# A three-stage deformable convolution on one core: one stage's loop written out, tiles placed elsewhere, small loads moved in their queue

## The chip, the core and the metric

The kernel runs on one core of one Trainium2 chip. Such a core has five engines with queues of their own: TensorE (PE in the rows; its weight loads are PEld), VectorE (DVE), ScalarE (ACT), GpSimd (POOL) and SyncE (SP), which here only issues transfers. Sixteen DMA engines move the data between device memory and the on-chip memory. Engines wait for each other on semaphores. The metric is the device time of one execution in microseconds; less is better.

## What is computed

The input x has 4 images of 64 x 64 pixels and 256 channels, coarse has 4 x 32 x 32 x 256. Cut to what matters, the reference is:

```python
def reference(x, coarse, attend_w, select_w, offset_w, om_w, om_b, dcn_w, dcn_b):
    fine = group_norm(x)                                    # 32 groups of 8 channels, over the image
    coarse_up = image_resize(coarse, (4, 64, 64, 256), "bilinear")
    attn = sigmoid(conv1x1(mean(fine, axis=(1, 2)), attend_w))
    fine_cal = conv1x1(fine * (attn + 1.0), select_w)
    align = conv1x1(concat([fine_cal, coarse_up * 2.0]), offset_w)
    om = conv3x3(align, om_w) + om_b                        # 216 channels: 8 groups x 9 taps x (y, x, mask)
    offsets, mask = om[..., :144], sigmoid(om[..., 144:])
    # for each pixel, group and tap: coarse_up at the shifted place, bilinear, times the mask
    sampled = deformable_gather(coarse_up, offsets, mask)   # 9 taps x 256 channels
    return x + relu(einsum("bhwkc,kcf->bhwf", sampled, dcn_w) + dcn_b) + fine_cal
```

## The kernel before

The work goes through three stages, and each engine has a program of its own for each of them.

The **first stage** (`statistics_and_weights`) loads x in 32 tiles of 512 pixels (`chunk`, four buffers). For each of them TensorE turns channels to the front (`turn_x`, L333), ScalarE copies the result out of TensorE's accumulators and stores it to device memory (`xt`, three buffers; L364, L366), and VectorE counts statistics (L447). Between the tiles TensorE multiplies the weights of the two convolutions into one (42 products, `merge`, L273), one product ahead of the first tile and six to each group of four tiles; VectorE splits each product into a high and a low part (L459, L462). Products 30 to 41 need sums of rows of the weights, which GpSimd makes (L406 to L410). SyncE's queue has, in this order, the identity, `offset_w`, the nine taps of `om_w` (L238), four tiles of x (L240), two small tables, and the other tiles in a loop (L247). GpSimd's queue has the rims and rows of coarse, `select_w`, the bias in 28 pieces (L397) and coordinates (L400); behind these issues it zeroes borders and makes the sums of rows. TensorE turns the rims after the eighth tile and rows of coarse after the twelfth (`turn_rims`, `turn_rows`); ScalarE scales the bias after the twelfth (L375).

The **second stage** (`offsets_and_calibration`) goes over the same 32 tiles as 4 batches (images) of 8 steps. It begins with the products of the coarse image's rims (`rim_products` on TensorE, L756, 12 of them in two banks by turns; `keep_rims` on ScalarE, L867, copies them out), then the means and variances over groups (L490, L495) and the gate. In each step TensorE calibrates a tile (L741), convolves the fine image (L798) and, a part per step, the coarse one (L772), and every second step turns rows of coarse (L731); ScalarE copies results out and makes the high parts of the fine rows (`keep_fine`, L862); VectorE mixes rows, makes the low parts (L1028), upsamples (L1067, L1088) and adds it all up (L1104 to L1113); SyncE loads x back and stores the offsets, GpSimd stores the rest. On each engine `loop` writes batch 0 out, runs batches 1 and 2 in a loop of two turns, and writes batch 3 out. On-chip memory of the first stage is used again here, in the order in which tiles are declared. So `inputs_stored` waits until the statistics are counted and the tiles of x are stored; SyncE, ScalarE, GpSimd and VectorE call it near the start of their programs.

The **third stage** (`sample_and_project`) weights and samples the coarse image in windows and projects it, in 64 strips.

Of the kernel before, what the change touches and what calls it, by code (L numbers as in the profile page):

```python
# [13 lines left out]
B, H, W, C = 4, 64, 64, 256  # L14
HC = H // 2
NG, NK = 8, 9
# [3 lines left out]
CH = C // 128  # L20
HP = H + 2
# [18 lines left out]
f32r = mybir.dt.float32r  # L40
# [125 lines left out]
def statistics_and_weights(nc, block, sem, lasting, x, coarse, attend_w, select_w, om_w, om_b, offset_w, ident_d, gmean_d, coords_d, ident, tables, held, xt_d,  # L166
# [9 lines left out]
    with ExitStack() as ctx:  # L176
# [55 lines left out]
        @block.sync  # L232
        def _(sp):
            sp.dma_start(ident[:], ident_d).then_inc(w_loaded, 16)
            sp.dma_start(ow[:], offset_w.rearrange("(i p) m -> p i m", p=128)).then_inc(w_loaded, 16)
            by_tap = om_w.rearrange("u v (m p) o -> (u v) p m o", p=128)
            for k in range(NK):
                sp.dma_start(omw[:, k], by_tap[k]).then_inc(tap_loaded[k], 16)  # L238
            for n in range(NBUF):
                sp.dma_start(chunk[n][:], x_v[n]).then_inc(x_loaded[n], 16)  # L240
            sp.dma_start(gmean, gmean_d).then_inc(consts, 16)
            sp.dma_start(att, attend_w.rearrange("(h p) f -> p h f", p=128)).then_inc(consts, 16)
            with sp.Fori(1, NS // NBUF) as m:
                for i in range(NBUF):

                    sp.wait_ge(x_turned, 2 * (NBUF * m + i - NBUF + 1))
                    sp.dma_start(chunk[i][:], x_v[bass.ds(NBUF * m + i, 1)].rearrange("o p t c -> (o p) t c")  # L247
                                 ).then_inc(x_loaded[i], 16)
# [132 lines left out]

        @block.gpsimd
        def _(pool):
            columns = coarse.rearrange("b h w c -> (b h) w c")
            for e in range(2):
                pool.dma_start(early.rim_raw[:, e], columns[:, (HC - 1) * e]).then_inc(early.rims_loaded, 16)
            pixels = coarse.rearrange("b h w c -> (b h w) c")
            pool.dma_start(early.first_row, pixels[0:HC]).then_inc(early.loaded, 16)
            for t in range(2):
                pool.dma_start(early.cs[:, t], pixels[HC + 128 * t:HC + 128 * t + 128]).then_inc(early.loaded, 16)  # L390
            pool.dma_start(early.sel[:], select_w.rearrange("(h p) f -> p h f", p=128)).then_inc(early.loaded, 16)
            with nc.allow_non_contiguous_dma(reason="216 bias values, once"):
                for k, t in ((k, t) for k in range(NK) for t in range(3)):
                    at, step = (2 * k + t, 2 * NK) if t < 2 else (2 * GK + k, NK)
                    for c, first, m in bias_pieces(TAPC * k + NG * t):
                        src = bass.AP(tensor=om_b.tensor, offset=at + step * first, ap=[[step, m], [1, 1]])
                        pool.dma_start(early.omb[c % OMC:c % OMC + m, c // OMC:c // OMC + 1], src).then_inc(early.loaded, 16)  # L397
            by_row = coords_d.rearrange("(j r c) n -> r j c n", j=BLK, r=4)
            for r in range(4):
                pool.dma_start(coords[32 * r:32 * r + 32], by_row[r]).then_inc(coords_loaded, 16)  # L400
            for t in cT[0] + cT[1]:
                nc.gpsimd.memset(t[:, :, :, CP:CP + 2].bitcast(f32), 0.0).then_inc(early.padded, 1)
            row = lambda dy: omw[:, 3 * dy:3 * dy + 3]
            for k in range(NK):
                pool.wait_ge(tap_loaded[k], 16)
            nc.gpsimd.tensor_tensor(mid[:, 1], row(0), row(2), ALU.add).then_inc(row_sums, 1)  # L406
            pool.wait_ge(row_sums, 1)
            nc.gpsimd.tensor_tensor(mid[:, 0], mid[:, 1], row(1), ALU.add).then_inc(row_sums, 1)
            pool.wait_ge(row_sums, 2)
            nc.gpsimd.tensor_tensor(mid[:, 1], mid[:, 1], row(1), ALU.subtract).then_inc(row_sums, 1)  # L410
# [136 lines left out]
def offsets_and_calibration(nc, block, sem, ended, counted, turned_stored, early, gate, xt_d, coarse, cpad, wf, wc, scale, shift, om_d, r_d, flag, shared, strip, tables):  # L547
# [12 lines left out]
    with ExitStack() as ctx:  # L560
# [4 lines left out]
        r = sb("r", [128, CH, 512])  # L565
        slab = [sb(f"slab{i}", [128, CH, 10, HP]) for i in range(2)]
        mix = [sb(f"mix{i}", [128, CH, 4, HP]) for i in range(2)]
        fine = [[sb(f"fine{i}_{q}", [128, 4, CH, 4, HP], f32r) for q in range(2)] for i in range(2)]
        z = sb("z", [OMC, 3, 2, NRING, VW])
        rim = sb("rim", [OMC, 6, 2, B * HC + 1])  # L570
        part = sb("part", [OMC, 2, 2, 4, VW])
        omT = [shared[0:OMC, 1024 * i:1024 * (i + 1)].rearrange("p (o y x) -> p o y x", o=2, y=8) for i in range(2)]
        ext = sb("ext", [OMC, 2, NS])
# [60 lines left out]
        def loop(e, batch, between=lambda: None):  # L634

            batch(0)
            between()
            with e.Fori(1, B - 1) as b:
                batch(b)
            batch(B - 1)  # L640


        def entered(e):
# [3 lines left out]
        def inputs_stored(e):  # L647
            e.wait_ge(*counted)
            for stored, value in turned_stored:
                e.wait_ge(stored, value)  # L650
# [71 lines left out]
        def _(pe):  # L722
# [96 lines left out]
            def batch(b):  # L819
                for n in range(SB):  # L820
# [12 lines left out]
                        pe.wait_ge(strip.sems["om_loaded"], 16 * OM_LOADS)  # L833
                        strip.turn_offsets(tb).then_inc(strip.sems["batched"], 1)
                    convolve(g, n, 1)
            loop(pe, batch)

            pe.wait_ge(s["flagged"], 1)
            pe.wait_ge(strip.sems["tb_out"], 1)
# [4 lines left out]
        @block.scalar  # L844
        def _(act):
            entered(act)
            inputs_stored(act)
            def keep_slab(g, i):
                if known(g):
                    w(act, "mixed", 4 * (g - 1))  # L850
# [61 lines left out]
            keep_groups(0, 0, 1, range(0, 1))  # L912
            keep_slab(1, 1)
            keep_groups(0, 0, 1, range(1, 2))
            keep_fine(0, 0)
            keep_groups(0, 0, 1, range(2, 3))
            split_coarse(1, 1)
# [2 lines left out]
            def batch(b):  # L920
                for n in range(SB):
# [9 lines left out]
                        act.wait_ge(strip.sems["tb_out"], 1)  # L931
                        strip.sigmoid().then_inc(strip.sems["masked"], 1)
                    keep_fine(g + 1, n + 1)
            loop(act, batch, lambda: pad_columns(act, cpad, s["rows_padded"], s["padded"]))
            act.wait_ge(s["padded"], 16 * 2)

        @block.gpsimd
        def _(pool):
            entered(pool)
            inputs_stored(pool)  # L940

            for t in slab:
                nc.gpsimd.memset(t[:], 0.0).then_inc(s["cleared"], 1)
            nc.gpsimd.memset(rim[:, :, :, B * HC], 0.0).then_inc(s["cleared"], 1)

            def store_r(g, i):
                if known(g):
                    w(pool, "r_done", 2 * (g + 1))
                    pool.dma_start(r_d.rearrange("(h p) x -> p h x", p=128)[:, :, bass.ds(RPAD + 512 * g, 512)], r[:]
                                   ).then_inc(r_stored, 16)  # L950

            store_r(0, 0)
            store_r(1, 1)

            def batch(b):
                for n in range(SB):
                    g = b * SB + n
                    store_r(g + 2, n + 2)
            loop(pool, batch)
            pool.wait_ge(r_stored, 16 * NS)  # L960

        @block.vector
        def _(dve):
# [152 lines left out]

            gate.variances(dve)
            gate.scales(dve)
            inputs_stored(dve)
            normalise(0, 0, 0)  # L1120
            dve.wait_ge(s["cleared"], CLEARED)
            add_x(0, 0)
# [8 lines left out]
            def batch(b):  # L1131
                for n in range(SB):
# [14 lines left out]
                    if prepares(g):  # L1147
# [2 lines left out]
                        dve.wait_ge(strip.sems["pchain"], NPOS)  # L1150
                        nc.vector.tensor_tensor(strip.coef[0], strip.lo[:, 0], strip.mask, ALU.mult
                                                ).then_inc(strip.sems["coef_ready"], 1)
            loop(dve, batch)
            farthest(NS - 1, SB - 1)


# [836 lines left out]
```

## Time and profile before

| | before |
|---|---|
| median of 3 runs (lowest to highest) | 3037.21 us (3033.69 to 3037.76) |
| the profiled execution, and its span from first to last instruction | 3035.96 us, 3034.3 us |
| TensorE (matmul) busy | 2950.8 us, 97% of the span |
| VectorE busy | 2495.8 us, 82% |
| ScalarE busy | 1490.5 us, 49% |
| GpSimd busy | 268.7 us, 9% |
| mean granted clock of TensorE | 0.987 of full speed |

The rows further down are of this one execution; times count from the start of its span. In a timeline a row has the start, the duration from the first to the last of the instructions that it merges, the engine, the line, the operation, what it writes and reads, how many there were, and in brackets the idle time ahead of it with what ended it ("issue": nothing that the profile shows). An engine that idles costs something only if the end waits for it.

### The profile page before, as it was taken

How to read it: one execution, taken by the hardware profiler on the slowest of the kernel's cores; microseconds unless marked ns; L12 is line 12 of the kernel's file. 1: busy time of each engine (PE TensorE's matmuls, PEld its weight loads, DVE VectorE, ACT ScalarE, POOL GpSimd, SP SyncE). 2: the span in 40 equal slices, each digit the busy share in tenths (PEclk: the TensorE clock that was granted, in tenths of full speed). 3: DMA queues.
4: the chain of work that ended last, by engine and by line, in shares of the span. 5: the costliest groups of instructions: out<-in, count | busy, mean ns of one | idle time of the engine just before them, and what ended most of it. 6: DMA issues, size and time to landing. Idle time of an engine off the chain costs nothing.

```text
span 3034.3 us, 84622 instructions
## 1 busy us (share of the span) xinstructions
PE 2950.8 (97%) x33542; PEld 2592.9 (85%) x33542; DVE 2495.8 (82%) x4298; ACT 1490.5 (49%) x2776; POOL 268.7 (9%) x491
## 2 busy tenths in 40 slices
PE   7899999999999959999999999999999999999998
PEld 7889999999999948888888888888888888888887
DVE  5578888888888898888888888888888888888881
ACT  2331221221222146666666666666666666666662
POOL 4000000000000010101011010101010111101010
PEclk9899999999999979999999999999999999999999
DMA  9642442332433242223323333332222322333332
GB/s 315 233 142 44 67 87 44 67 64 44 67 64 53 33 70 56 60 67 66 77 64 58 67 58 66 74 68 58 66 66 58 81 58 63 59 65 60 66 63 53
DMA packets 452505, 226.89 MB, mean 75 GB/s; under 512 B 232244, under 2 KB 430500, under 8 KB 451956
## 3 DMA queue, kind: packets, MB, share of 16 engines
q1 hardware_dynamic: 414912, 159.66, 27.6%
q10 hardware_dynamic: 30700, 43.15, 4.2%
q0 software_dynamic: 6512, 18.73, 2.1%
q8 instruction: 273, 4.47, 0.6%
q14 instruction: 108, 0.88, 0.1%
HBM read 104.73 MB, written 72.01 MB: 58 GB/s over the span
## 4 chain that ended last, share of the span: by engine, by line
PE 62%; DVE 2%; issue 1%; POOL 0%; DMA 0%; ACT 0%; SPq 0%; POOLq 0%; DVEq 0%
PE eb L1685 34%; PE tb L1268 16%; PE vb L1290 10%; PE eb L1303 1%; PE tb L124 1%; DVE wt L1262 1%; DVE part L1067 0%; DMA rt<-r_d 0%; DVE taps_all L1248 0%; DVE taps_all L1245 0%; DVE part L1088 0%; DVE taps_all L1231 0%; DVE val L1643 0%; POOL val L1459 0%; POOL res L1488 0%
## 5 line engine op out<-in xcount | busy, mean ns | idle before, releaser
L1685 PE MATMUL eb<-val,wd 128*128 128x256 f32 (+1 forms) x4680 | 1216.7, 383 | 2.9 <-POOL gate L1481 2.9
L1273 ACT COPY wtT<-tb 128x512 f32<-128x512 f32 x1152 | 666.4, 585 | 623.2 <-PE tb L1268 621.7
L1685 PEld LDWEIGHTS eb<-val,wd 128*128 128x128 f32 x4680 | 792.6, 190 | 124.0 <-issue 60.8
L1268 PE MATMUL tb<-ident,wt 128*128 128x128 f32 x4608 | 696.0, 274 | 23.4 <-DVE wt L1262 20.4
L1262 DVE TENSOR_TENSOR wt<-taps_all 128x768 f32<-128x768 f32 x768 | 698.8, 952 | 24.3 <-PE tb L1268 21.9
L1268 PEld LDWEIGHTS tb<-ident,wt 128*128 128x128 f32 x4608 | 571.3, 141 | 132.7 <-DVE wt L1262 24.1
L798 PE MATMUL conv<-fine,wf 128*108 128x256 f32 x4464 | 565.7, 287 | 4.0 <-DVE shared L1113 4.0
L798 PEld LDWEIGHTS conv<-fine,wf 128*108 128x108 f32 x4464 | 548.3, 172 | 19.1 <-issue 14.4
L1643 DVE COPY val<-vb 128x432 f32<-128x432 f32 (+1 forms) x384 | 212.9, 554 | 256.7 <-PE vb L1290 256.4
L772 PE MATMUL zb<-cT,wc 128*108 128x272 f32 (+1 forms) x1728 | 236.3, 296 | 0.0
L772 PEld LDWEIGHTS zb<-cT,wc 128*108 128x108 f32 x1728 | 231.0, 175 | 1.0 <-issue 1.0
L893 ACT COPY z<-zb 108x238 f32<-108x238 f32 (+2 forms) x192 | 54.9, 324 | 341.5 <-PE zb L772 341.5
L1459 POOL COPY val<-val 128x12 f32<-128x12 f32 x256 | 100.6, 425 | 1322.3 <-ACT val L1545 889.4
L1545 ACT COPY val<-vb 128x432 f32<-128x432 f32 (+1 forms) x384 | 201.0, 523 | 19.7 <-PE vb L1290 8.2
L1067 DVE SCALAR_TENSOR_TENSOR part<-z,part 108x544 f32<-108x544 f32 (+2 forms) x304 | 177.6, 632 | 4.4
L1245 DVE SCALAR_TENSOR_TENSOR taps_all<-taps_all 128x1152 f32<-128x1152 f32 x128 | 173.0, 1351 | 3.9 <-ACT taps_all L1241 3.9
L1236 ACT ACTIVATE taps_all<-taps_all 128x1152 f32<-128x1152 f32 x128 | 150.4, 1175 | 36.3 <-DVE taps_all L1231 36.3
L1241 ACT ACTIVATE taps_all<-taps_all,k 128x1152 f32<-128x1152 f32 x128 | 161.7, 1263 | 0.1
L1290 PE MATMUL vb<-wtT,win 64*32 64x144 f32 x8192 | 158.2, 286 | 2.7 <-DVE val L1643 2.3
L1290 PE MATMUL vb<-wtT,shared 64*32 64x144 f32 x8192 | 157.8, 286 | 2.2 <-issue 2.2
L1290 PEld LDWEIGHTS vb<-wtT,win 64*32 64x32 f32 x8192 | 119.6, 105 | 25.3 <-issue 24.6
L1290 PEld LDWEIGHTS vb<-wtT,shared 64*32 64x32 f32 x8192 | 119.3, 105 | 23.6 <-issue 23.5
(165 smaller groups left out, 2513.7 us busy)
## 6 DMA issues: line engine op xcount, KB each, us to landing
val<-val SPq DMA_DIRECT2D x128, 396.0 KB, 3.8
held<-om_d SPq DMA_DIRECT2D x1152, 12.0 KB
chunk<-in_x SPq DMA_DIRECT2D x32, 512.0 KB, 6.1
xt_d<-xt ACTq DMA_DIRECT2D x32, 512.0 KB, 5.6
xs<-xt_d SPq DMA_DIRECT2D x32, 512.0 KB, 4.3
r_d<-r POOLq DMA_DIRECT2D x32, 512.0 KB, 6.1
rt<-r_d SPq DMA_DIRECT2D x63, 256.0 KB, 4.5
out<-ot ACTq DMA_DIRECT2D x63, 256.0 KB, 2.1
```

What stands on the lines that cost most here:

```text
L772: last = nc.tensor.matmul(bank[0:OMC, 0:m * cols].rearrange("p (y x) -> p y x", y=m), wc[wp][:, h, dy, dx, OMC * o:OMC * (o + 1)], cT[i % ...
L798: last = nc.tensor.matmul(product(g, o, j), wf[wp][:, h, j, dx, OMC * o:OMC * (o + 1)], fine[i % 2][ip][:, j, h, :, dx:dx + W], start=(k = ...
L1067: last = nc.vector.scalar_tensor_tensor(out=pr(t, at, m), in0=zr(dy, place, m), scalar=factor, in1=add_to, op0=ALU.mult, op1=ALU.add)
L1241: nc.scalar.activation(tap[q], tap[q], ACT.Identity, bias=k34[:], scale=-0.5).then_inc(chain, 1)
L1245: nc.vector.scalar_tensor_tensor(out=tap[q], in0=tap[q], scalar=0.5, in1=tap[q], op0=ALU.mult, op1=ALU.max).then_inc(chain, 1)
L1262: return nc.vector.tensor_tensor(wt[b][:, PER * d:PER * (d + 1), WQ * u:WQ * (u + 1)].rearrange("p k (a b) -> p k a b", a=WIN), of_rows(0) ...
L1268: last = nc.tensor.transpose(tb[b][:, 128 * j:128 * j + 128], wt[half][:, 4 * i + j, :], ident[:])
L1273: return nc.scalar.copy(dst, src) if e == "act" else nc.vector.tensor_copy(dst, src)
L1290: last = nc.tensor.matmul(bank_of(u, v)[32 * c:32 * c + 32, :, :, at:at + 4], win[part, window(j), 32 * c:32 * c + 32], weights[:, c, :, : ...
L1545: nc.scalar.copy(val[:, 0, :, 6 * p + 2:6 * p + 6, x:x + values.shape[3]], values).then_inc(sems["kept_near"], 1)
L1643: nc.vector.tensor_copy(val[:, 1, :, 6 * p + 2:6 * p + 6, x:x + values.shape[3]], values).then_inc(sems["kept_far"], 1)
L1685: done = nc.tensor.matmul(eb[q][:, 256 * fo:256 * fo + rows], wd[:, half, k, 128 * fo:128 * fo + 128], val[:, half, k, at:at + rows // W, ...
```

## The change

In the first stage, GpSimd waits for the nine taps of the weights at the head of its program, ahead of its small loads, and no longer behind them ahead of the sums of rows. In the second stage, the fine rows' tiles are declared behind `z` and `rim`, not ahead of them; ScalarE calls `inputs_stored` ahead of its first `keep_fine` and no longer at its start, GpSimd and VectorE don't call it any more, SyncE does as before. TensorE, ScalarE and VectorE write all four batches out (`written_out`); SyncE and GpSimd keep their loops.

```diff
@@ statistics_and_weights, GpSimd's program
         def _(pool):
+            for k in range(NK):
+                pool.wait_ge(tap_loaded[k], 16)
             columns = coarse.rearrange("b h w c -> (b h) w c")
@@
             row = lambda dy: omw[:, 3 * dy:3 * dy + 3]
-            for k in range(NK):
-                pool.wait_ge(tap_loaded[k], 16)
             nc.gpsimd.tensor_tensor(mid[:, 1], row(0), row(2), ALU.add).then_inc(row_sums, 1)
@@ offsets_and_calibration
         mix = [sb(f"mix{i}", [128, CH, 4, HP]) for i in range(2)]
-        fine = [[sb(f"fine{i}_{q}", [128, 4, CH, 4, HP], f32r) for q in range(2)] for i in range(2)]
         z = sb("z", [OMC, 3, 2, NRING, VW])
         rim = sb("rim", [OMC, 6, 2, B * HC + 1])
+        fine = [[sb(f"fine{i}_{q}", [128, 4, CH, 4, HP], f32r) for q in range(2)] for i in range(2)]
         part = sb("part", [OMC, 2, 2, 4, VW])
@@
+        def written_out(batch, between=lambda: None):
+            for b in range(B):
+                batch(b)
+                if b == 0:
+                    between()
@@ TensorE
-            loop(pe, batch)
+            written_out(batch)
@@ ScalarE
             entered(act)
-            inputs_stored(act)
@@
             keep_groups(0, 0, 1, range(1, 2))
+            inputs_stored(act)
             keep_fine(0, 0)
@@
-            loop(act, batch, lambda: pad_columns(act, cpad, s["rows_padded"], s["padded"]))
+            written_out(batch, lambda: pad_columns(act, cpad, s["rows_padded"], s["padded"]))
@@ GpSimd
             entered(pool)
-            inputs_stored(pool)
@@ VectorE
             gate.scales(dve)
-            inputs_stored(dve)
             normalise(0, 0, 0)
@@
-            loop(dve, batch)
+            written_out(batch)
```

## Rows read from the trace of the kernel before

**Rows 1.** Table by stretch: length, busy of each engine, granted clock, DMA, GB/s

```profile
core 0: us, PE busy (x) PEld busy (x) DVE busy (x) ACT busy (x) POOL busy (x), PEclk, DMA share, GB/s
0.00:22.50 22.50, 7.12 (x24) 5.53 (x24) 3.66 (x8) 1.28 (x1) 21.27 (x47) 1.00 0.95 301
22.50:117.00 94.50, 89.15 (x553) 86.82 (x554) 73.69 (x240) 30.88 (x60) 16.13 (x3) 0.98 0.92 310
117.00:131.00 14.00, 8.77 (x56) 7.69 (x55) 9.31 (x22) 5.82 (x12) 0.56 (x1) 0.71 0.86 316
...
169.50:627.90 458.40, 454.46 (x3330) 422.27 (x3328) 392.43 (x698) 110.32 (x262) 11.61 (x16) 1.00 0.38 73
...
1131.00:3034.30 1903.30, 1892.11 (x25802) 1610.51 (x25800) 1565.68 (x2529) 1199.26 (x2123) 194.13 (x388) 1.00 0.30 64
```

**Rows 2.** Timeline of TensorE, the first two turns of x

```profile
22.51 1.97 PE L333 MATMUL xps<-ident,chunk 128*128 128x128 f32 x8 [6.92 <-DMA chunk<-in_x]
...
28.75 1.04 PE L333 MATMUL xps<-ident,chunk 128*128 128x128 f32 x8
```

**Rows 3.** Timeline of GpSimd in the first stage

```profile
1.44 1.31 POOL L386 DMA_DIRECT2D held<-in_L_conv_coarse  x2 [0.84 <-POOLq L1983]
...
18.97 2.22 POOL L400 DMA_DIRECT2D coords<-in_coords  x4
...
21.48 5.73 POOL L406 TENSOR_TENSOR mid<-omw 128x2592 f32<-128x2592 f32 x1
...
33.08 5.71 POOL L410 TENSOR_TENSOR mid<-mid,omw 128x2592 f32<-128x2592 f32 x1
```

**Rows 4.** Queues (packets, MB, share): GpSimd's to 22.5 us; SyncE's, 12 to 22.5

```profile
q0 software_dynamic: 1168, 0.82, 12.7%
...
q1 hardware_dynamic: 4183, 3.64, 107.4%
```

**Rows 5.** Rate of all transfers, 40 slices of 22.5 to 45 us

```profile
GB/s 373 423 398 285 342 247 315 386 387 368 385 399 413 388 402 233 147 158 191 397 410 402 384 384 406 391 377 217 204 248 399 408 404 348 279 382 390 381 222 182
```

**Rows 6.** Line 366, stores of x between 30 and 60 us

```profile
DMA to landing us min/median/max: 5.2/5.9/7.1
```

**Rows 7.** Timeline of ScalarE after the twelfth tile

```profile
62.02 0.20 ACT L375 ACTIVATE omb<-omb 108x2 f32<-108x2 f32 x1 [0.46 <-ACT xt L364]
```

**Rows 8.** Timelines of ScalarE, VectorE and TensorE, passage from first to second stage

```profile
127.50 0.38 ACTq L366 DMA_DIRECT2D xt_d<-xt  x1
130.47 0.27 ACT L867 COPY rim<-conv 108x128 f32<-108x128 f32 x1 [3.00 <-DMA xt_d<-xt]
...
128.44 1.99 DVE L522 BATCH_NORM_AGGREGATE mv<-held 128x2 f32<-128x48 f32 x8
...
130.79 1.34 PE L756 MATMUL conv<-cT,wc 128*108 128x128 f32 x6 [3.00 <-ACT rim L867]
...
141.65 0.54 PE L490 MATMUL small<-mv,held 128*128 128x8 f32 x2
```

**Rows 9.** Timeline of TensorE: calibrations at two boundaries of batches, then the convolution

```profile
373.50 3.60 PE L741 MATMUL cal<-xn,sel 128*128 128x512 f32 x8
...
401.55 3.60 PE L741 MATMUL cal<-xn,sel 128*128 128x512 f32 x8
...
599.68 3.60 PE L741 MATMUL cal<-xn,sel 128*128 128x512 f32 x8
...
630.11 3.69 PE L741 MATMUL cal<-xn,sel 128*128 128x512 f32 x8 [2.21 <-issue]
633.24 7.01 PE L798 MATMUL conv<-fine,wf 128*108 128x256 f32 x53
```

**Rows 10.** Timeline of VectorE at the second of these boundaries

```profile
629.51 0.75 DVE L1113 TENSOR_TENSOR shared<-part,conv 108x256 f32<-108x256 f32 x2
632.68 0.34 DVE L994 TENSOR_TENSOR z<-z,rim 108x96 f32<-108x96 f32 x1 [2.42 <-issue]
```

**Rows 11.** Lines 397 and 949: GpSimd's issues of the bias and of r (duration ns min/median/max)

```profile
L397 POOL DMA_DIRECT2D omb<-in_L_conv_om_b x28: 502/508/527, 5.0 to 18.5; - x28
...
L949 POOL DMA_DIRECT2D r_d<-r x32: 725/725/786, 156.8 to 1015.5; - x32
```

## The prediction

> **What bounds the kernel now.** I read the table by stretch first [rows 1]. Sampling, from 1131 us on, is 1903.3 us long and TensorE is busy for 1892.11 of them; the change touches nothing there, so I carry it over unchanged. In the offsets' stage TensorE works 454.46 of 458.40 us from its first convolution to 627.90, where the loop jumps: work on another engine is worth nothing there, unless TensorE itself stands. What is left are the places where TensorE stands and nobody else bounds: the head of the kernel (7.12 busy of the first 22.50 us), the passage between the first two stages, and that jump. The change has one edit for each, so I looked at these three in the timelines, and at what each is waiting for.
>
> **Part 1: small loads behind the weights.** TensorE idles 6.92 us until the first tile of x has landed, at 22.51 [rows 2]. SyncE's queue has the weights ahead of that tile, and GpSimd's queue runs beside it: its 34 issues of rims, rows, select weights and bias start at 1.44 us, four of coordinates follow at 18.97 [rows 3]. The loads are bound by the 16 DMA engines, not by issue: from 12 to 22.5 us, when GpSimd's larger loads are through, SyncE's queue alone keeps them at 107.4%, and up to 22.5 us GpSimd's takes 12.7% [rows 4]. So GpSimd's share is 0.127 x 22.5 = 2.86 us of all engines. With the wait for the nine taps moved ahead of them none of these issues comes before the last tap has landed, and that tap is directly ahead of the first tile of x. At the saturated rate the tile comes 2.86 / 1.074 = **2.7 us** earlier. The ends are 0 (all of it comes back later) and 6.92 (the whole wait).
>
> Does the gain hold to the end of the stage? From the first tile on TensorE is busy for 89.15 of 94.50 us [rows 1] and the second tile is turned without a wait [rows 2], so a start 2.7 us earlier is an end 2.7 us earlier, if nothing that was moved comes too late. Each thing behind the new wait, in GpSimd's order: the last tap would be in at about 18.8 us (by now it is before 21.48, where the row sums start without a wait [rows 3]); the 34 issues take 17.5 us (1.44 to 18.97 [rows 3]), so the last small load is issued near 36.3 and, with the 6 us that a store takes then [rows 6], lands near 42. The rims are needed when their turn comes after the eighth tile, long after they are in; the rest first by ScalarE's bias scaling, now at 62.02 [rows 7], then at 59.3: 17 us to spare. Coordinates are out near 39, zeroing follows at once, and the three row sums take 3 x 5.7 us [rows 3], to near 57; they are wanted with the sixth of eight groups of tiles, so not before 22.5 + 0.625 x 94.5 = 81.6, less 2.7.
>
> The bytes don't vanish: 0.82 MB [rows 4] then fall between 20 and 42 us, beside loads and stores of x. In 40 slices from 22.5 to 45 us the engines reach 423 GB/s and fall under 200 in four, down to 147 [rows 5]; 0.82 MB need 2 us at that peak, and the mean of these slices, 336, leaves (423 - 336) / 423 x 22.5 = 4.6 us. Nearest to a wait are the stores: a tile of x is kept every 94.5 / 32 = 2.95 us, three buffers give 8.9 us, less 1.5 for the copies and the issue, so a store may take 7.4 us. It takes 5.9 in the median and 7.1 at most [rows 6]. Cost of the collision: I take 0, with 2.7 as the other end.
>
> A rule speaks against this edit. Issues that ran while VectorE had little to do would stand beside its work of the first stage. In the rows GpSimd's issues of r beside a VectorE busy for 392.43 of 458.40 us [rows 1] take 725 ns in the median and 786 at most, those of the bias at the head 502 to 527 [rows 11], and the last row sum, beside a working VectorE, takes 5.71 us as the first takes 5.73 [rows 3]. So I see no block. The Trainium skill (SBUF — State Buffer, section "SBUF: two separate sides") says that GpSimd cannot write the descriptors of its DMAs while VectorE runs an operation that holds both shared ports. By that rule the issues would stretch; what that would do here is the last rival.
>
> **Part 2: stored tiles over the fine rows.** After the last tile's copy ScalarE issues its store at 127.50 (0.38 us), then waits 3.00 us for the stores, and copies the first rim product only at 130.47; TensorE, which has two rim products in two banks, stands until 130.79 [rows 8]. Worked out from the declared sizes, the stored tiles lie at bytes 89512 to 101800 of a partition. Today the end of z, the rim and part lie there; with fine declared last but for part, z and rim end at 63472, and only the low half of the second fine buffer (from 88816) and part overlap. ScalarE's first fine copy is ahead of all writes to these two, so its later wait covers VectorE as well, and GpSimd's zeroing touches none of it. ScalarE thus starts the rims at about 127.95 instead of 130.47: **2.5 us**. What comes next: ten more rim products, each directly behind the other, then the mean over groups at 141.65 [rows 8]. It also needs VectorE's last statistics, done at 128.44 + 1.99 = 130.43, nearly 9 us earlier than the new 139.2; so the 2.5 us pass through. SyncE still waits for the stores ahead of its loads of x, so to about 130.4 as now; the first use is VectorE's normalising, behind those means and the gate, over 9 us later, and a load or store takes 6. ScalarE's wait, moved ahead of the first fine copy, stands behind the first calibrated tiles, so behind the same means, and is met by then; queued behind it are the fine copies, the first convolution's input, which lose nothing. Ends: 0 and the 3.0 us of the stall.
>
> **Part 3: batches written out.** Two batches of four run in a loop. From calibration to calibration an even step takes 401.55 - 373.50 = 28.05 us, and this one goes from the first batch straight into the loop's body; at the loop's jump it takes 630.11 - 599.68 = 30.43 us, of which 2.21 is idle without any releaser [rows 9]. VectorE has its own such idle, 2.42 us, at the same place [rows 10]. Written out, TensorE has no jump there: **2.4 us**. What would be late next is VectorE: it ends its sums at 629.51 + 0.75 = 630.26 [rows 10] and TensorE needs them for the convolution, now at 633.24 [rows 9], then at 630.86: 0.6 us of room. VectorE's own jump and ScalarE's go in the same edit, beside a TensorE that is busy: nothing by themselves. Against it stands 1 more batch of code per engine; the loop's body, the first and the last batch already run as straight code at the same pace, so I take 0. Other end: a fetch stall of the same 2.2 us left at the boundary, so a gain of 0.
>
> **The sum.** 2.7 + 2.5 + 2.4 = 7.6 us. The profiled execution took 3035.96 us (span 3034.3, 1.7 around it) and would take 3028.4; the median of the runs is 3037.21, 1.25 above it, and gives **3029.6 us**. That is 0.25% less; about 0.2%, 6.1 us, is what a measurement of this kernel can tell from no change, so two of the three terms alone would not show.
>
> **The rivals.** First: the head's gain is given back. Stores have 7.4 - 7.1 = 0.3 us to spare at their worst [rows 6]; if the moved bytes delay several of them, ScalarE's copies, VectorE's statistics and with them the merged products slip until the 2.7 us are spent: 3037.2 - 4.9 = 3032.3. For it speaks that margin, against it the dips [rows 5]. Second: one of the two others doesn't do what it says, because a fetch stall remains at the written-out boundary (3032.0) or because ScalarE finds another wait ahead of the rims (3032.1). Against it: the straight boundary [rows 9], and the products that were ready in both banks. Third: more than forecast. The granted clock over 117 to 131 us is 0.71 on average [rows 1], so it is at the lower level, 1.2 GHz, in a part of it; if a closed gap brought back the upper level early in the rims, ten products, now (141.65 - 130.79) / 10 = 1.09 us each [rows 8], would at half of that give 5 us more: 3024. Nothing in the trace ties this gap to the clock's return, so it has little weight. Last, on the other side: VectorE holds up GpSimd's issues. If the 17.5 us become more than 17.5 + 17 = 34.5, so if each issue takes twice its time, ScalarE waits for the bias, TensorE for ScalarE, and each further microsecond is one of the whole. The gain is used up where it takes 2.4 times (17.5 + 17 + 7.6 = 42.1); at three times the last load lands at 18.8 + 52.5 + 6 = 77, 18 us late: 3029.6 + 18 = 3048. The issues beside a busy VectorE [rows 11] speak against it.
>
> **Chances.** Forecast 0.58, head given back 0.20, one of the others missing 0.13, more gained 0.04, issues held up 0.05. The forecast's own spread is about 1.5 us either way; the two middle cases lie near 3032 with 1.5 above. The range from 3026.3 to 3033.8 takes in these three and leaves out the two far ones and some edges. Faster by over 0.2% means under 3031.1: most of the forecast's case, the case of more, and a little of the middle ones, 0.60. Within 0.2%: 0.35. Slower: 0.05.
>
> **What would show it.** TensorE's first turn of x near 19.8 us and no wait for a small load or a store up to the end of that stage (else the first or last rival); its last turn 2.7 us earlier. The first rim copy within half a microsecond of ScalarE's last store issue, the mean over groups 5.2 us earlier than now. No idle of 2 us without a releaser on TensorE at the start of the third batch, and 28.05 us for that step. Sampling as long as before. I am wrong if a new wait appears behind GpSimd's small loads, if the step at the boundary stays above 30 us, or if the head's 2.7 us are gone by the end of the first stage.

## The result, and the profile after

| | before | after |
|---|---|---|
| median of 12 runs each, taken side by side | 3037.93 us | 3029.99 us |
| ratio, with its 95% interval | | 0.9977 (0.9968 to 0.9985) |
| the profiled execution, and its span | 3035.96 us, 3034.3 us | 3029.53 us, 3027.7 us |

The change takes 7.9 us out of the kernel (3037.93 - 3029.99), where 7.6 had been forecast. One of the twelve executions after took 3092.32 us, at a mean granted clock of 0.937 instead of 0.985 to 0.987; the ratio leaves it out, and the median of the other eleven is 3029.96. A second session, with the kernel after run again as `c1_after`, gave 3028.18 us beside 3036.74, a ratio of 0.9972 (0.9960 to 0.9983). The quotient of the two medians of the table, 0.9974, lies inside its interval.

First the page of the kernel after: the span, and each engine's busy time with its share of the span. TensorE's and VectorE's work is what it was, to 1.3 us; what has gone is idle time.

```profile
span 3027.7 us, 83921 instructions
...
PE 2952.1 (98%) x33542; PEld 2593.2 (86%) x33542; DVE 2494.7 (82%) x4298; ACT 1491.0 (49%) x2776; POOL 269.2 (9%) x491
```

**The head.** Timeline of TensorE in the kernel after, from its second group of products to the second turn of x; it answers to [rows 2].

```profile
11.75 3.25 PE L273 MATMUL wps<-omw,owT 128*128 128x216 f32 x8 [0.78 <-DVE owT L468]
19.82 1.97 PE L333 MATMUL xps<-ident,chunk 128*128 128x128 f32 x8 [4.82 <-DMA chunk<-in_x]
21.58 3.65 PE L273 MATMUL wps<-omw,owT 128*128 128x216 f32 x16
25.07 1.04 PE L333 MATMUL xps<-ident,chunk 128*128 128x128 f32 x8
```

The first turn starts at 19.82 instead of 22.51, 2.69 us earlier. GpSimd's timeline (it answers to [rows 3]) shows what was moved to pay for it; the last line is ScalarE's bias scaling, the first that needs the small loads:

```profile
19.19 1.31 POOL L388 DMA_DIRECT2D held<-in_L_conv_coarse  x2 [18.59 <-DMA omw<-in_L_conv_om_w]
...
22.80 13.93 POOL L399 DMA_DIRECT2D omb<-in_L_conv_om_b  x28
36.72 2.22 POOL L402 DMA_DIRECT2D coords<-in_coords  x4
...
50.86 5.71 POOL L410 TENSOR_TENSOR mid<-mid,omw 128x2592 f32<-128x2592 f32 x1
...
58.33 0.20 ACT L375 ACTIVATE omb<-omb 108x2 f32<-108x2 f32 x1 [0.46 <-ACT xt L364]
```

The last row sum ends at 56.57, near the 57 that was worked out. The bias scaling waits for ScalarE's own copy, 0.46 us as before [rows 7], and for no load: nothing behind the new wait came too late. The queues of the kernel after up to 22.5 us (packets, MB, share of 16 engines) are down to one; GpSimd's, with 12.7% in [rows 4], has no line any more:

```profile
q1 hardware_dynamic: 7331, 7.00, 95.1%
```

**The passage.** Timelines of ScalarE, VectorE and TensorE in the kernel after, from the last stores of x to the mean over groups; they answer to [rows 8].

```profile
125.38 0.38 ACTq L366 DMA_DIRECT2D xt_d<-xt  x1
125.87 0.27 ACT L873 COPY rim<-conv 108x128 f32<-108x128 f32 x1 [0.53 <-PE cal L763]
...
126.31 1.99 DVE L522 BATCH_NORM_AGGREGATE mv<-held 128x2 f32<-128x48 f32 x8
...
121.32 1.64 PE L333 MATMUL xps<-ident,chunk 128*128 128x128 f32 x8 [1.14 <-DMA chunk<-in_x]
...
126.19 1.34 PE L763 MATMUL conv<-cT,wc 128*108 128x128 f32 x6 [0.72 <-ACT rim L873]
...
137.05 0.54 PE L490 MATMUL small<-mv,held 128*128 128x8 f32 x2
```

ScalarE copies the first rim product 0.49 us after it began to issue its last store, not 2.97 us, and no wait for a store stands between. From the last turn to the mean over groups TensorE needs 15.73 us (137.05 - 121.32) where it needed 18.32. The mean over groups comes 4.60 us earlier, not the 5.2 of the forecast, because the last turn is only 2.01 earlier.

**The boundary of batches.** Timeline of TensorE in the kernel after, calibrations 596.93 to 653.47; it answers to [rows 9].

```profile
596.93 3.60 PE L748 MATMUL cal<-xn,sel 128*128 128x512 f32 x8
...
624.97 3.60 PE L748 MATMUL cal<-xn,sel 128*128 128x512 f32 x8
628.00 9.33 PE L805 MATMUL conv<-fine,wf 128*108 128x256 f32 x72
```

The step takes 28.04 us instead of 30.43, and the idle time without a releaser is gone: 2.39 us.

**The ledger.** The lead of after over before at points that TensorE passes in both traces, for this pair of profiles and for the pair of the second session (`c2_before`, `c1_after`):

| TensorE reaches | before | after | lead | c2_before | c1_after | lead |
|---|---|---|---|---|---|---|
| first turn of x | 22.51 | 19.82 | 2.69 | 22.42 | 19.62 | 2.80 |
| last turn of x | 123.33 | 121.32 | 2.01 | 122.66 | 119.87 | 2.79 |
| mean over groups | 141.65 | 137.05 | 4.60 | 141.29 | 134.86 | 6.43 |
| calibration ahead of the coarse rows at 200 us | 178.25 | 173.56 | 4.69 | 177.98 | 171.43 | 6.55 |
| calibration two steps on | 231.90 | 229.19 | 2.71 | 233.79 | 227.01 | 6.78 |
| start of the third batch | 630.11 | 624.97 | 5.14 | 631.99 | 622.79 | 9.20 |
| end of the stage (turn of `far`) | 1070.63 | 1065.35 | 5.28 | 1072.53 | 1063.22 | 9.31 |
| end of the span | 3034.3 | 3027.7 | 6.6 | 3035.0 | 3026.4 | 8.6 |

The three terms stand in both pairs (the middle one, from the last turn to the mean over groups, as 2.59 and 3.64). What lies between them doesn't repeat: -0.68 or -0.01 within the first stage, -1.98 or +0.23 over the two steps at 200 us, +1.3 or -0.7 in the sampling (6.6 - 5.28, 8.6 - 9.31), which no edit touches and whose length varies from 1960.6 to 1966.0 us over all 13 profiles.

Most of what the first pair loses on the way is TensorE's clock. Table by stretch of the kernel after (columns as in [rows 1]): the wait behind the twelfth tile, what follows it, and the stretch behind the wait for coarse rows.

```profile
57.00:60.00 3.00, 0.76 (x7) 0.59 (x6) 2.17 (x5) 1.08 (x3) 0.00 (x0) 1.00 1.00 348
60.00:63.50 3.50, 3.50 (x15) 3.25 (x14) 0.80 (x4) 0.71 (x2) 0.00 (x0) 0.54 0.76 269
197.00:203.30 6.30, 5.55 (x10) 2.91 (x11) 6.16 (x10) 1.30 (x3) 0.00 (x0) 0.50 0.00 1
```

Timeline of TensorE in the kernel after, the same two places:

```profile
59.44 0.63 PE L289 MATMUL turned<-ident,cs 128*128 128x128 f32 x4 [2.24 <-DVE cT L306]
59.90 2.73 PE L273 MATMUL wps<-omw,owT 128*128 128x216 f32 x8
...
197.75 1.11 PE L738 MATMUL turned<-ident,cs 128*128 128x128 f32 x4 [3.34 <-DMA cs<-in_L_conv_coarse]
198.66 6.07 PE L748 MATMUL cal<-xn,sel 128*128 128x512 f32 x8
```

And the same in the kernel before:

```profile
63.13 0.63 PE L289 MATMUL turned<-ident,cs 128*128 128x128 f32 x4 [2.24 <-DVE cT L306]
63.59 1.63 PE L273 MATMUL wps<-omw,owT 128*128 128x216 f32 x8
...
201.90 1.12 PE L731 MATMUL turned<-ident,cs 128*128 128x128 f32 x4 [2.79 <-DMA cs<-in_L_conv_coarse]
202.81 4.65 PE L741 MATMUL cal<-xn,sel 128*128 128x512 f32 x8
```

Both kernels wait 2.24 us for the coarse rows behind the twelfth tile. In the profile of after the clock then falls to its lower level, 1.2 GHz (0.54 on average over 60.00 to 63.50), and eight products take 2.73 us; in that of before they take 1.63. At 200 us both wait for a tile of coarse rows and both fall. In after the wait is 0.55 us longer, and most of the calibration, 198.66 to 203.30, runs at the lower level: from its start to the next convolution TensorE needs 5.51 us (204.17 - 198.66), in before 4.09.

### The profile page after: what moved, and what is told of

It reads as the page before. It is cut to its first block, busy times and chain, and to the rows that moved or that the text cites. A ratio compares the mean times of both kernels' runs of the same rounds, so it can differ in the third digit from the quotient of the medians.

```text
span 3027.7 us, 83921 instructions
## 1 busy us (share of the span) xinstructions
PE 2952.1 (98%) x33542; PEld 2593.2 (86%) x33542; DVE 2494.7 (82%) x4298; ACT 1491.0 (49%) x2776; POOL 269.2 (9%) x491
## 4 chain that ended last, share of the span: by engine, by line
PE 62%; DVE 2%; issue 0%; POOL 0%; DMA 0%; ACT 0%; SPq 0%; POOLq 0%; DVEq 0%
PE eb L1690 34%; PE tb L1273 16%; PE vb L1295 10%; PE eb L1308 1%; PE tb L124 1%; DVE wt L1267 1%; DVE part L1073 0%; DMA rt<-r_d 0%; DVE taps_all L1253 0%; DVE taps_all L1250 0%; DVE part L1094 0%; DVE taps_all L1236 0%; DVE val L1648 0%; POOL val L1464 0%; POOL res L1493 0%
```

## The experiments

The theory was the prediction's: three independent terms, GpSimd's bytes at the head, ScalarE's wait for the stores, and TensorE's own jump. Its rivals: at the head, that the number of GpSimd's early issues and not their engine time sets the delay; at the boundary, that the engines go in step, so that VectorE's jump binds as soon as TensorE's is gone. The first four runs do one part each, the third part in two halves, on the kernel before, and share one set of its runs (3037.35 us). The fifth splits the first part. The `b` runs ask where the rest of the variable losses comes from. Intervals are about 0.0009 to either side, 2.7 us.

**One part: the wait at the head of GpSimd's program.**

```diff
+            for k in range(NK):
+                pool.wait_ge(tap_loaded[k], 16)
             columns = coarse.rearrange("b h w c -> (b h) w c")
@@
             row = lambda dy: omw[:, 3 * dy:3 * dy + 3]
-            for k in range(NK):
-                pool.wait_ge(tap_loaded[k], 16)
```

> The kernel before with the first part alone: GpSimd waits for the nine taps ahead of its small loads. Theory of shares: the first tile of x is turned at 19.8 us instead of 22.51 (2.7 earlier), whatever the other parts do, and the whole gains 2 to 3 us, less what idle gaps behind it cost in granted clock (in the changed kernel the lead was 3.69 us at the second tile and 2.0 at the last turn of x). Rival, all given back: first turn at 19.8, last turn of x at 123.3 as before, the whole within 0.5 us. Rival, the clock: the lead at the last turn differs from 2.0 according to whether the granted clock falls in the gap after the twelfth tile (about 60 us): with a fall 2.0, without one 3.7.

Measured: 3033.91 us, ratio 0.9988 (0.9979 to 0.9997), so 3.4 us. Timeline of TensorE in this run:

```profile
19.79 1.97 PE L333 MATMUL xps<-ident,chunk 128*128 128x128 f32 x8 [4.79 <-DMA chunk<-in_x]
```

and of ScalarE, at the passage:

```profile
126.02 0.38 ACTq L366 DMA_DIRECT2D xt_d<-xt  x1
128.99 0.27 ACT L867 COPY rim<-conv 108x128 f32<-108x128 f32 x1 [3.00 <-DMA xt_d<-xt]
```

The first turn is 2.72 us earlier by this edit alone, and ScalarE still waits its 3.00 us, as it must with the other parts left out. In this execution the clock fell behind the twelfth tile, as in after, and the last turn, at 121.60, is 1.73 earlier.

**One part: the stored tiles over the fine rows.**

```diff
-        fine = [[sb(f"fine{i}_{q}", ...
         z = sb("z", ...
         rim = sb("rim", ...
+        fine = [[sb(f"fine{i}_{q}", ...
@@
-            inputs_stored(act)
@@
+            inputs_stored(act)
             keep_fine(0, 0)
@@
-            inputs_stored(pool)
@@
-            inputs_stored(dve)
```

> The kernel before with the second part alone: fine rows' tiles declared behind z and rim, ScalarE's wait for the stores later, none on GpSimd and VectorE. Theory: the first stage as before (last turn of x at 123.3), the first rim copy at 127.9 to 128.0 instead of 130.47, the mean over groups 2.5 us earlier (139.1 instead of 141.65), the whole 2.5 us less if the lead outlives the first steps of the offsets' stage. Rival, the collision with the padding copies of the coarse image: the turn of coarse rows near 200 us waits as long or longer than the 2.79 us of before and the lead after it is 0 to 1.5 us. Rival, no effect: the first rim copy stays behind the stores' landing, above 130.

Measured: 3036.08 us, ratio 0.9994 (0.9985 to 1.0003), which alone tells nothing. The trace does. Timeline of ScalarE:

```profile
129.26 0.38 ACTq L366 DMA_DIRECT2D xt_d<-xt  x1
129.76 0.27 ACT L866 COPY rim<-conv 108x128 f32<-108x128 f32 x1 [0.53 <-ACT xt L364]
```

and of TensorE:

```profile
125.30 1.97 PE L333 MATMUL xps<-ident,chunk 128*128 128x128 f32 x8 [2.00 <-DMA chunk<-in_x]
...
140.94 0.54 PE L490 MATMUL small<-mv,held 128*128 128x8 f32 x2
```

The wait is gone, and from the last turn to the mean over groups TensorE takes 15.64 us, 2.68 less than before's 18.32. But the last turn stands 1.97 us later than before's, so the first rim copy comes at 129.76 and not at the expected 128, and the mean over groups only 0.71 earlier. Of these 1.97 us, 0.85 were there by the sixteenth tile (in this execution the clock fell behind the twelfth, in before's not), and most of the rest is waits for the last tiles of x (2.00 us ahead of the last turn, not 1.08).

**One part: TensorE's batches alone, then ScalarE's and VectorE's alone.**

```diff
 # a3_pe
-            loop(pe, batch)
+            written_out(batch)
 # a4_actdve
-            loop(act, batch, lambda: pad_columns(act, cpad, s["rows_padded"], s["padded"]))
+            written_out(batch, lambda: pad_columns(act, cpad, s["rows_padded"], s["padded"]))
@@
-            loop(dve, batch)
+            written_out(batch)
```

> The kernel before with TensorE's batches alone written out; ScalarE and VectorE keep their loops. Theory: TensorE's own jump was the cost: the step that took 30.43 us takes 28.05, and the whole is 2.4 us shorter. Rival, the lockstep: VectorE, whose own idle at its jump is 2.42 us, is late next, and the step still takes 28.6 to 30.4 us with TensorE waiting for it. Rival, fetch: an idle of about 2 us without a releaser stays at the boundary.

> The kernel before with ScalarE's and VectorE's batches written out, TensorE in its loop. Theory: nothing, within 0.5 us; VectorE's idle of 2.42 us at the boundary is gone and TensorE's step there still takes 30.4 us. Rival: TensorE's hole was due to the others, the step takes 28.05 us and the whole gains 2.4.

Measured: 3035.93 us for TensorE alone, ratio 0.9994 (0.9985 to 1.0003); 3036.79 for the others, 0.9998 (0.9989 to 1.0007). Neither time can be told from before; the traces can. Timeline of TensorE with its own batches written out:

```profile
604.27 3.60 PE L749 MATMUL cal<-xn,sel 128*128 128x512 f32 x8
...
632.33 3.60 PE L749 MATMUL cal<-xn,sel 128*128 128x512 f32 x8
...
653.25 9.03 PE L806 MATMUL conv<-fine,wf 128*108 128x256 f32 x72 [1.46 <-DVE shared L1121]
...
662.56 3.60 PE L749 MATMUL cal<-xn,sel 128*128 128x512 f32 x8
```

and of VectorE, still in its loop:

```profile
637.43 0.34 DVE L1002 TENSOR_TENSOR z<-z,rim 108x96 f32<-108x96 f32 x1 [2.58 <-issue]
```

The step with the boundary takes 28.06 us, as written out. The next takes 30.23, where before it took 28.61 (658.72 - 630.11): VectorE jumps at 635 to 637, falls 2.58 us behind, and 16 us later TensorE waits 1.46 us for its sums. The two steps together take 58.29 us against 59.04: 0.75 of the 2.4 us is kept. With VectorE and ScalarE written out and TensorE in its loop they take 30.70 and 28.60, so nothing. In the kernel after they take 28.04 and 28.50. TensorE's 2.4 us are only to be had with VectorE's jump gone too. Whether ScalarE's jump has a part in it no run shows, as it was never written out apart from VectorE's.

**Bytes or issues: the bias ahead of the wait, the large loads behind.** As in the first experiment, but the 28 issues of the bias stay at the head.

```diff
+            with nc.allow_non_contiguous_dma(reason="216 bias values, once"):
+                ...
+            for k in range(NK):
+                pool.wait_ge(tap_loaded[k], 16)
             columns = coarse.rearrange("b h w c -> (b h) w c")
```

> The kernel before with the larger small loads (rims, rows, select weights, 0.8 MB) behind the nine taps, but the 28 issues of the bias left at the head. Theory, bytes and engine time: GpSimd's queue took 3.7% of the engines from 12 to 22.5 us, when only the bias was left on it, so about 0.4 to 0.6 us of the 2.7 stay: first turn of x at 20.2 to 20.5. Rival, the number of issues or small packets is what costs: first turn at 21.5 or later.

Measured in a single execution: 3032.99 us beside 3039.59. Timeline of TensorE:

```profile
20.26 1.97 PE L333 MATMUL xps<-ident,chunk 128*128 128x128 f32 x8 [6.63 <-DMA chunk<-in_x]
```

With 28 of the 34 issues back at the head, 2.25 us remain of the 2.72 of the first experiment (22.51 - 20.26). Most of the delay came from the DMA engines' time of six larger loads, not from how many issues there were.

**What is left: transfers beside the coarse rows.** On the kernel after, ScalarE issues the copies that pad the coarse image at 189 us instead of 166, behind the step whose coarse rows come late.

```diff
             split_coarse(1, 1)
-            pad_rows(act, coarse, cpad, s["rows_padded"])
@@ batch
                     keep_fine(g + 1, n + 1)
+                    if isinstance(g, int) and g == 0:
+                        pad_rows(act, coarse, cpad, s["rows_padded"])
```

> The changed kernel with the padding copies of the coarse image issued one step later on ScalarE, at the end of the first step of the offsets' stage instead of ahead of it. Theory: these copies are what the load of coarse rows waits behind; that load lands 4 to 6 us after its issue at 183, TensorE doesn't wait for it (3.34 us in the changed kernel), the granted clock doesn't fall at 197 us, and the lead over the kernel before grows by 4 to 6 us: 3024 to 3026. Rival, only moved: another load (of x, or of the next coarse rows) waits for the copies instead, gain under 1 us. Rival, clock alone: the wait goes, the clock falls all the same, gain 3 us.

Measured: 3023.49 us, 0.9945 of 3039.59 (0.9932 to 0.9959), where after stood at 0.9977 in its own session; by the medians that is somewhat more than was expected. Timeline of TensorE:

```profile
194.07 0.60 PE L738 MATMUL turned<-ident,cs 128*128 128x128 f32 x4
194.50 3.60 PE L748 MATMUL cal<-xn,sel 128*128 128x512 f32 x8
```

No wait and no lower clock: the two steps at 200 us take 49.19 us instead of 55.63. In the kernel after, the two 128 KB loads of coarse rows issued at 183.3 and 183.8 us land after 5.5 and 13.9 us beside those copies; here, issued at 183.1 and 183.6, after 4.5 and 5.5. Landing of these two loads, in the kernel after and here:

```profile
DMA to landing us min/median/max: 5.5/9.7/13.9
DMA to landing us min/median/max: 4.5/5.0/5.5
```

**What is left: the gaps behind the turned coarse rows.** On the kernel after, VectorE makes the rows that TensorE turns two tiles earlier.

```diff
                     count(NBUF * m + i)
-                if m == 2:
-                    dve.wait_ge(early.padded, 4)
-                    rest_of_rims(dve)
-                if m == 3:
-                    dve.wait_ge(early.c_hi, 2)
-                    rest_of_rows(dve, 1, 8)
+                    if (m, i) == (2, 1):
+                        dve.wait_ge(early.padded, 4)
+                        rest_of_rims(dve)
+                    if (m, i) == (3, 1):
+                        dve.wait_ge(early.c_hi, 2)
+                        rest_of_rows(dve, 1, 8)
```

> The changed kernel with VectorE's low parts of the rims and of the first coarse rows two tiles earlier (after the tenth and fourteenth tile instead of the twelfth and sixteenth). Theory: the two gaps of TensorE after the twelfth and sixteenth tile (2.24 and 2.27 us) close, the granted clock stays at its upper level there, and the last turn of x comes 4 to 8 us earlier: 3022 to 3026. Rival, the stage is bound by its transfers: without the gaps the tiles or the stores are late, gain under 2 us, with waits of TensorE or ScalarE for a transfer in the middle of the stage.

Measured: 3024.73 us, 0.9950 of 3039.59 (0.9936 to 0.9964). Timeline of TensorE:

```profile
57.50 0.60 PE L289 MATMUL turned<-ident,cs 128*128 128x128 f32 x4
57.93 1.63 PE L273 MATMUL wps<-omw,owT 128*128 128x216 f32 x8
...
113.51 1.09 PE L333 MATMUL xps<-ident,chunk 128*128 128x128 f32 x8 [0.97 <-DMA chunk<-in_x]
...
119.53 1.34 PE L763 MATMUL conv<-cT,wc 128*108 128x128 f32 x6 [3.50 <-ACT rim L873]
```

The waits behind the twelfth and the sixteenth tile, 2.24 and 2.27 us, are gone and with them both falls of the clock. From the twelfth to the fourteenth tile's turn, and from the sixteenth to the eighteenth, TensorE needs 6.57 us each, in after 10.68 and 10.58, and the last turn stands 7.81 us earlier than in after. Part of it is given back: ScalarE is now late with the last tiles, which wait for stores, and TensorE stands 3.50 us ahead of the rims.

**Both, and the kernels again.** `b3_both` has both edits. The last three runs repeat after, before and both in another session.

> Both of the edits before in one kernel. Theory: they add, as they lie in different stages: 8 to 13 us less than the changed kernel, 3017 to 3022. Rival: the second stage's start is bound by something that does not move, and the sum is no more than the larger one.

> The changed kernel once more, beside the version with both further edits, with a second profile. Question: do the about 2 us of the lead that were lost around 200 us (two steps of 25.10 + 30.53 us against 24.56 + 29.09 before) belong to the change, or does the time at the lower clock differ from execution to execution? Theory, execution: the wait for coarse rows is 2.8 to 3.7 us and the two steps take anything from 53.6 to 56.1, another sum than 55.63 now. Rival, the change: 55.4 to 55.9 again. First turn of x at 19.7 to 20.0 and the first rim copy 0.5 us behind the last store's issue in either case.

> The kernel before once more, for a second profile. Theory, execution: the two steps at 200 us take another sum than 53.65 us, up to 56.1. Rival, the change: 53.4 to 53.9 again. First turn of x at 22.4 to 22.7, the wait of 3.0 us ahead of the first rim copy, the step at the loop's jump 30.4 to 30.7 us.

> The version with both further edits once more, on one chip with the changed kernel. Theory: 12 to 14 us less than the changed kernel beside it, no wait for coarse rows, two steps of 21.13 + 28.06 us, no gap of TensorE after the twelfth and sixteenth tile. Rival, the chip or the day made the difference: under 8 us.

Measured: `b3_both` 3017.04 us, 0.9927 of 3039.59 (0.9913 to 0.9940); `c1_after` 3028.18 and `c3_both` 3016.14 beside 3036.74, 0.9972 (0.9960 to 0.9983) and 0.9927 (0.9913 to 0.9940); `c2_before`, a single execution, 3036.69. The two edits together are worth 12.0 us beside after in the same session, more than the change itself. The two steps at 200 us take 55.58 us in `c1_after` (227.01 - 171.43), by itself inside the band of its rival; but in `c2_before` they take 55.81 (233.79 - 177.98) and not the 53.65 of the first profile of before. So the 2 us that the first pair lost there belong to the execution and not to the change. `c1_after` also shows the passage with the clock up; timeline of its TensorE:

```profile
119.87 1.09 PE L333 MATMUL xps<-ident,chunk 128*128 128x128 f32 x8 [1.01 <-DMA chunk<-in_x]
...
125.15 0.79 PE L763 MATMUL conv<-cT,wc 128*108 128x128 f32 x6 [2.77 <-ACT rim L873]
125.78 0.73 PE L763 MATMUL cal<-cT,wc 128*108 128x128 f32 x6
126.34 1.15 PE L763 MATMUL conv<-cT,wc 128*108 128x128 f32 x6
127.30 1.28 PE L763 MATMUL cal<-cT,wc 128*108 128x128 f32 x6
```

The rims' first products run at the upper level here (0.73 to 0.79 us, later 1.28), in after all at the lower from 126.19 on. So the rim stretch, from the restart to the mean over groups, takes 9.71 us in `c1_after` and 10.86 in after (137.05 - 126.19). That is a part of the lead of 6.43 us at the mean over groups.

## Why the prediction came out, and where it did not

**The start of the first stage: right, by its mechanism.** GpSimd's share of the engines was priced at 2.7 us, and the first turn came 2.69, 2.72 and 2.80 us earlier in three profiles. The engine time of the larger loads pays, not the number of issues: with the 28 bias issues back at the head 2.25 of the 2.72 remain (the fifth experiment).

**An issue beside VectorE: right.** The 28 bias issues now stand beside a VectorE that is busy for 11.45 of these 13.93 us, and take 502, 508 and 527 ns (lowest, median, highest), what they took at the head [rows 11]. Line 399 and the table by stretch of the kernel after:

```profile
L399 POOL DMA_DIRECT2D omb<-in_L_conv_om_b x28: 502/508/527, 22.8 to 36.2; - x28
22.80:36.73 13.93, 13.93 (x91) 13.76 (x90) 11.45 (x36) 4.29 (x8) 13.93 (x30) 1.00 1.06 368
```

The Trainium skill (SBUF — State Buffer, section "SBUF: two separate sides") says that GpSimd can't write its descriptors while VectorE runs an operation that locks the pair of ports. In this stretch VectorE counts statistics (L447) and splits products that it reads out of TensorE's accumulators (L459, L462), and no run here shows whether one of these locks the ports. So the row is no test of that rule, and the prediction's step from the rule to stretched issues had no row behind it. What the row shows is that this mix of operations holds none of the issues up, and with that the last rival falls.

**"A start 2.7 us earlier is an end 2.7 us earlier": right in size only where the clock allows.** It held in the second pair (2.79) and not in the first (2.01) nor with the head's edit alone (1.73). What failed is the step that took the rest of the stage as unchanged. No load and no store takes the difference: it is 1.68 us that TensorE loses at the lower level behind the same wait of 2.24 us, against 0.99 that the first pair gained behind the first turn. From the twelfth to the fourteenth tile's turn it needs 9.00 us (before, `a4_actdve`, `a5_bias_first`, `b1_pad_later`, `c1_after`, `c2_before`) or 10.68 (after, `a1_head`, `a2_stores`, `a3_pe`), and both values occur with and without the moved loads. Why the clock stays up in one execution and not in the other stays open. That the stores would pay up to 2.7 us, the first rival, was not seen: ahead of the last tile but one ScalarE does wait for a store, but for 2.45 us in after and 2.44 in before.

**The stores: right.** 2.5 us were forecast. From the issue of ScalarE's last store to its first rim copy it is 2.48 less in after (2.97 to 0.49), and from the last turn to the mean over groups 2.59 and 2.68 (after, `a2_stores`). Nothing was late behind it: the statistics end at 128.30, 9 us ahead of the mean, as worked out. The rival with the clock had a piece of truth: in `c1_after` the rims start at the upper level, and the stretch is 1.15 us shorter still; that makes the 3.64 of the second pair, and is far from the 5 us of that rival.

**The jump: the sum right, a step wrong.** The 2.4 us came (2.39 in after), but the prediction put them down to TensorE's jump and gave VectorE's nothing: "VectorE's own jump and ScalarE's go in the same edit, beside a TensorE that is busy: nothing by themselves". TensorE's jump alone is worth 0.75 us, VectorE's and ScalarE's alone nothing, all together 2.4. The two engines lose the same time at the same place, each hiding the other's loss. The 0.6 us of room that were named lay at VectorE's last sums ahead of its jump; its 2.42 us of idle behind them [rows 10] come after that point and cost TensorE only in the following step. The row for it was among those read, and "nothing by itself" was not the same as "not needed".

**The sum.** 2.69 + 2.59 + 2.39 = 7.7 us, by the profiles of after and before, against 7.9 in the medians. Of the first pair's span only 6.6 are left: +0.99 at the head (the products behind the first turn took 3.65 us, not 4.65; the tables print a granted clock of 1.00 there in both, so the cause stays open), -1.68 by the clock behind the twelfth tile, -1.98 behind the coarse rows (0.55 of longer wait, 1.42 of clock), +1.3 in the sampling and some tenths between. Two of these are nearly as large as a term of the sum and not one of them was in the prediction. That the sum comes within 0.3 us of the medians is partly luck: they go both ways, and the 12 executions of each kernel spread over 5 to 6 us without the long one.

## What to carry to other kernels

While the DMA engines were saturated, small loads in another queue cost the path their share of the engines' time: that share over the stretch, divided by the saturated one, gave 2.7 us, and 2.69 to 2.80 were measured. Before a loop is written out for one engine, look at which other engine stands at the same jump; here two losses in step were one gain, and only when both went. And look at what a wait leaves behind: two short waits for coarse rows, and one load behind a large copy, were worth 12.0 us here, more than the three places where TensorE plainly stood.

## What the runs showed of the hardware that was not expected

- A jump of a loop costs TensorE and VectorE each an idle of its own without a releaser: 2.21 to 2.48 us on TensorE (from before to `a4_actdve`), 2.42 to 2.72 on VectorE (from before to `c2_before`). In `a1_head` the clock fell behind TensorE's 2.46 us (0.69 on average over 629.84 to 635.30), and the step that follows took 30.30 us instead of 28.61.
- The same wait of 2.24 us is followed by the lower level in four of the ten profiles that have it and not in six; one of 2.27 us, four tiles later, in all ten. The first costs 1.68 us beyond the wait where the clock falls. Behind the longer waits at 200 us (2.79 to 3.71 us) the calibration that follows took 4.65 to 6.18 us instead of 3.60 in all ten profiles that have such a wait.
- A 128 KB load that lands after 4.9 us in the median took 13.9 us beside copies of 1 MB within device memory, and 5.5 with the copies issued behind it.
